# Row buffers filled with the fields' last rows ahead of the gathers, and a bound on each gather in place of clamped indices

### What does this kernel compute?

```python
fidx = jnp.arange(F)[None, :]
sp_emb = emb_tables[fidx, sp_input]          # (2048, 26, 32)
lin_vals = lin_tables[fidx, sp_input, 0]     # (2048, 26)
lin_output = ds_input @ lin_w.T + lin_b + jnp.sum(lin_vals, axis=1, keepdims=True)
s = jnp.sum(sp_emb, axis=1)
bi_pooled = 0.5 * (s * s - jnp.sum(sp_emb * sp_emb, axis=1))
x = jnp.concatenate([bi_pooled, ds_input], axis=1)
h = jax.nn.relu(x @ w1.T + b1)               # 45 -> 256
h = jax.nn.relu(h @ w2.T + b2)               # 256 -> 128
out = jax.nn.sigmoid(h @ fw.T + fb + lin_output)
```

### What does the change do?

The last row of each field is an additional input, `last`. At the start, SyncE's queue loads it broadcast to all partitions (`last_rows`), and fills the row buffers of tiles 1 and 2 and `end_rows` with the last rows of their fields. From tile 3 on, ScalarE copies the last rows into a buffer when the tile before in it is reduced (`refill`), and the gathers of the tile wait for that. Each gather has a bound, the last row of its field in the table: an index above it moves nothing, and the buffer keeps the last row there. Tile 0 is still clamped, to the one last row. From tile 1 on, an index is cut at 12,500, one above the table. The table in HBM has no additional rows. The scratch space for the descriptors is set to 4096 bytes a partition.

```diff
@@ -117,6 +117,14 @@
     SPLIT = GF[LAST] - 5
     END_PARTS = [range(SPLIT, GF[LAST] - 2), range(GF[LAST] - 2, GF[LAST] - 1), range(GF[LAST] - 1, GF[LAST])]
 
+    CUT_OF = [len([f for f, c in CUT if t in (c, c + 1)]) for t in range(TILES)]
+
+    FIRST_FILLS = RING - 1 + sum(CUT_OF[1:RING]) + 1
+
+    REFILL_AT = {j + 1: t + RING for j, t in TILE_AT.items()}
+    REFILL_AT[NJ - 4] = TILES - 1
+    assert sorted(REFILL_AT.values()) == list(range(RING, TILES)) and len(REFILL_AT) == TILES - RING
+
     def gathered_until(t):
 
         return 16 * sum(GF[u] for u in range(t % RING, t + 1, RING))
@@ -166,8 +174,7 @@
             return ctx.enter_context(nc.semaphore(name))
 
         field_base = sb("field_base", [P, F], i32)
-        last_row_i = sb("last_row_i", [P, 1], i32)
-        last_row = sb("last_row", [P, 1])
+        last_rows = sb("last_rows", [P, F * W])
         first_raw = sb("first_raw", [P, F + TILES], i32)
         first_wrap = sb("first_wrap", [P, F + TILES], i32)
         key_cat = sb("key_cat", [P, TILES], i32)
@@ -319,6 +329,18 @@
             sp.dma_start(linw_sb[:, :], linw).then_inc(weights_in, 16)
             sp.dma_start(dense_sb[:, :, :].rearrange("p t d -> p (t d)"), dense_cols).then_inc(weights_in, 16)
 
+            sp.dma_start(last_rows[:, :], last.broadcast_to([P, F * W])).then_inc(last_in, 16)
+            for t in range(1, RING):
+                n = CUT_OF[t]
+                for g in range(n):
+                    f = FIELDS[t][g]
+                    sp.dma_start(rows[t][:, g * W:(g + 1) * W], last[:, f * W:(f + 1) * W].broadcast_to([P, W])).then_inc(first_filled, 16)
+                sp.dma_start(rows[t][:, n * W:GF[t] * W],
+                             last[:, FIELDS[t][n] * W:].broadcast_to([P, (GF[t] - n) * W])).then_inc(first_filled, 16)
+            sp.dma_start(end_rows[:, :, BOTH],
+                         last[:, FIELDS[LAST][SPLIT] * W:].rearrange("o (f w) -> o f w", w=W).broadcast_to([P, GF[LAST] - SPLIT, W]),
+                         ).then_inc(first_filled, 16)
+
             sp.wait_ge(col_step, 8)
             sp.dma_start(codes_dram.rearrange("(r k) p -> r (k p)", k=2), col_code[:, :]).then_inc(codes_out, 16)
             sp.wait_ge(codes_out, 16)
@@ -351,7 +373,6 @@
         @block.gpsimd
         def _(pool):
             pool.iota(field_base[:, :], pattern=[[ROWS, F]], base=0, channel_multiplier=0).then_inc(made_ids, 1)
-            pool.iota(last_row_i[:, :], pattern=[[1, 1]], base=CATS - 1, channel_multiplier=APART_BY).then_inc(made_ids, 1)
             pool.iota(key_i[:, 0, :], pattern=[[P, CHUNKS]], base=0, channel_multiplier=1).then_inc(made_ids, 1)
             pool.iota(key_i[:, 1, :], pattern=[[-P, CHUNKS]], base=0, channel_multiplier=-1).then_inc(made_ids, 1)
             pool.iota(sub_i[:, :], pattern=[[1, J]], base=0, channel_multiplier=0).then_inc(made_ids, 1)
@@ -363,9 +384,11 @@
             for t in range(TILES):
                 if t < 2:
                     pool.wait_ge(idx_set, t + 1)
+                if 1 <= t < RING:
+                    pool.wait_ge(first_filled, 16 * FIRST_FILLS)
                 if t >= RING:
 
-                    pool.wait_ge(reduced, 2 * (t - RING + 1))
+                    pool.wait_ge(refilled, t - RING + 1)
                 pool.nop(nofuse=True)
                 for g in range(GF[t]):
                     n = sum(GF[:t]) + g
@@ -379,6 +402,7 @@
                     pool.indirect_dma_start(
                         out=to, out_offset=None, in_=table[:, :],
                         in_offset=bass.IndirectOffsetOnAxis(ap=row_idx[:, at:at + 1], axis=0),
+                        bounds_check=FIELDS[t][g] * ROWS + CATS - 1, oob_is_err=False,
                     ).then_inc(landed, 16)
 
         @block.vector
@@ -386,21 +410,21 @@
             def first_rows():
 
                 nc.vector.tensor_scalar(first_wrap[:, :], first_raw[:, :], 0, CATS, ALU.is_lt, ALU.mult).then_inc(key_step, 1)
+                dve.wait_ge(key_step, 1)
+                nc.vector.scalar_tensor_tensor(first_wrap[:, :], first_raw[:, :], CATS - 1, first_wrap[:, :], ALU.min,
+                                               ALU.add).then_inc(key_step, 1)
                 dve.wait_ge(key_step, 2)
-                nc.vector.scalar_tensor_tensor(first_wrap[:, :], first_raw[:, :], last_row[:, 0:1], first_wrap[:, :], ALU.min,
-                                               ALU.add).then_inc(key_step, 1)
-                dve.wait_ge(key_step, 3)
                 nc.vector.scalar_tensor_tensor(row_idx[:, 0:F], first_wrap[:, 0:F], 0, field_base[:, :], ALU.max,
                                                ALU.add).then_inc(idx_set, 1)
                 nc.vector.tensor_scalar(key_cat[:, :], first_wrap[:, F:], 0, CATS - 1, ALU.max, ALU.min).then_inc(key_step, 1)
-                dve.wait_ge(key_step, 4)
+                dve.wait_ge(key_step, 3)
                 nc.vector.tensor_scalar(key_hi[:, :], key_cat[:, :], 7, None, ALU.arith_shift_right).then_inc(key_step, 1)
                 nc.vector.tensor_scalar(key_lo[:, :], key_cat[:, :], P - 1, None, ALU.bitwise_and).then_inc(key_step, 1)
+                dve.wait_ge(key_step, 5)
+                nc.vector.tensor_scalar(key_hi[:, :], key_hi[:, :], MUL, None, ALU.mult).then_inc(key_step, 1)
                 dve.wait_ge(key_step, 6)
-                nc.vector.tensor_scalar(key_hi[:, :], key_hi[:, :], MUL, None, ALU.mult).then_inc(key_step, 1)
+                nc.vector.tensor_scalar(key_cat[:, :], key_hi[:, :], SHIFT, None, ALU.arith_shift_right).then_inc(key_step, 1)
                 dve.wait_ge(key_step, 7)
-                nc.vector.tensor_scalar(key_cat[:, :], key_hi[:, :], SHIFT, None, ALU.arith_shift_right).then_inc(key_step, 1)
-                dve.wait_ge(key_step, 8)
                 nc.vector.scalar_tensor_tensor(key_code[:, :], key_cat[:, :], P, key_lo[:, :], ALU.mult,
                                                ALU.add).then_inc(key_step, 1)
 
@@ -409,7 +433,7 @@
                 wrap = masked[1][:, :, :].rearrange("p t m -> p (t m)")[:, 0:TILES * F]
                 nc.vector.tensor_scalar(wrap, idx_raw[:, :], 0, CATS, ALU.is_lt, ALU.mult).then_inc(idx_step, 1)
                 dve.wait_ge(idx_step, 1)
-                nc.vector.scalar_tensor_tensor(idx_raw[:, :], idx_raw[:, :], last_row[:, 0:1], wrap, ALU.min,
+                nc.vector.scalar_tensor_tensor(idx_raw[:, :], idx_raw[:, :], CATS, wrap, ALU.min,
                                                ALU.add).then_inc(idx_step, 1)
                 dve.wait_ge(idx_step, 2)
                 nc.vector.scalar_tensor_tensor(
@@ -596,8 +620,7 @@
             nc.vector.memset(idle[:, :], 0.0).then_inc(made_idle, 1)
             nc.vector.memset(x_and_y[X_GAP, SAMPLES[F_G]], 0.0).then_inc(gaps_cleared, 1)
             nc.vector.memset(w1_sb[X_GAP, :], 0.0).then_inc(gaps_cleared, 1)
-            dve.wait_ge(made_ids, 5)
-            nc.vector.tensor_copy(last_row[:, :], last_row_i[:, :]).then_inc(key_step, 1)
+            dve.wait_ge(made_ids, 4)
             nc.vector.tensor_copy(key_of[:, :], key_i[:, 0, :]).then_inc(consts_made, 1)
             nc.vector.tensor_copy(minus_key[:, :], key_i[:, 1, :]).then_inc(consts_made, 1)
             nc.vector.memset(one[:, :], 1.0).then_inc(consts_made, 1)
@@ -769,6 +792,17 @@
                 act.wait_ge(gathered[t % RING], gathered_until(t))
                 square_rows(t, t, 0, GF[t])
 
+            def refill(t):
+
+                act.wait_ge(reduced, 2 * (t - RING + 1))
+                n = CUT_OF[t]
+                for g in range(n):
+                    f = FIELDS[t][g]
+                    nc.scalar.copy(rows[t % RING][:, g * W:(g + 1) * W], last_rows[:, f * W:(f + 1) * W])
+                end = SPLIT if t == LAST else GF[t]
+                f = FIELDS[t][n]
+                nc.scalar.copy(rows[t % RING][:, n * W:end * W], last_rows[:, f * W:(f + end - n) * W]).then_inc(refilled, 1)
+
             def square_sums(m):
                 w = COLS[m]
                 act.wait_ge(folded, m + 1)
@@ -828,6 +862,8 @@
             act.wait_ge(key_spread, 4)
             make_gates(1, 0, ACT_GATES[1])
             act.wait_ge(weights_in, 16 * 7)
+
+            act.wait_ge(last_in, 16)
 
             for j in range(NJ - 2):
                 if j in HIDDEN:
@@ -861,6 +897,8 @@
                     make_gates(j + 2, FIRST_ACT, ACT_GATES[j + 2])
                     relu2(HIDDEN[j])
                     sigmoid(HIDDEN[j])
+                if j in REFILL_AT:
+                    refill(REFILL_AT[j])
             square_picks(BLOCKS - 1, 0, 2)
             square_picks(BLOCKS - 1, 2, TB)
             square_sums(PAIR_G)
@@ -1136,7 +1174,8 @@
         "first": np.concatenate([sp[:P], np.ascontiguousarray(sp[:, 0].reshape(B // P, P).T)], axis=1),
         "sparse": np.ascontiguousarray(sp.reshape(B // P, P, F).transpose(1, 0, 2)).reshape(P, (B // P) * F),
```

(14 more changed lines are left out.)

### Where does the old version spend its time?

The page is one execution under the profiler, slowest core; times in us unless marked ns, Lnnn a source line. Parts: engine busy times, 40 slices in busy tenths (PEclk is TensorE's granted clock), DMA queues, the critical chain, the costliest instruction groups (busy, mean ns, idle before and its releaser), DMA issues.

```text
span 390.7 us, 5622 instructions
## 1 busy us (share of the span) xinstructions
PE 382.5 (98%) x1797; PEld 326.5 (84%) x1798; DVE 341.1 (87%) x385; ACT 272.4 (70%) x500; POOL 288.1 (74%) x309
## 2 busy tenths in 40 slices
PE   8999999999999999989999999999999989999997
PEld 5888888888888888878888888888888875767764
DVE  7989998989799997958999997875999999899853
ACT  6999967548697775836886683774986798671253
POOL 5877777777777777777777777777777777777770
PEclk9999999999999999999999999999999999999999
DMA  7541243122511611251124311241115111111110
GB/s 220 127 155 21 28 132 84 22 27 46 171 28 24 197 27 23 26 192 27 27 29 134 83 30 27 57 164 19 28 28 197 22 14 13 15 15 13 15 14 4
DMA packets 17725, 24.70 MB, mean 63 GB/s; under 512 B 6189, under 2 KB 16655, under 8 KB 16658
## 3 DMA queue, kind: packets, MB, share of 16 engines
q1 hardware_dynamic: 8160, 19.29, 15.2%
q0 software_dynamic: 9536, 5.05, 12.2%
HBM read 24.28 MB, written 0.05 MB: 62 GB/s over the span
## 4 chain that ended last, share of the span: by engine, by line
PE 80%; DVE 8%; issue 5%; ACT 3%; DMA 3%; DVEq 0%; ACTq 0%; POOLq 0%
PE cand L911 37%; PE cand L914 37%; DVE masked L499 2%; DMA stage<-tabs 2%; DVE low L486 1%; PE bank_b L958 1%; DVE gates L474 1%; ACT gates L737 1%; PE cand L958 1%; PE bank_b L968 1%; PE bank_b L974 1%; DMA rows<-table,row_idx 1%; DVE pick_sums L541 1%; PE cand L968 1%; DVE picks L507 1%
## 5 line engine op out<-in xcount | busy, mean ns | idle before, releaser
L379 POOL DMA_INDIRECT rows<-table,row_idx x293 | 282.2, 963 | 91.4 <-issue 70.1
L911 PE MATMUL cand<-high,gates 128*128 128x462 f32 x826 | 310.4, 376 | 1.3 <-DVE low L486 1.3
L914 PE MATMUL cand<-low,gates 128*128 128x462 f32 x826 | 307.9, 373 | 0.0
L911 PEld LDWEIGHTS cand<-high,gates 128*128 128x128 f32 x826 | 155.8, 189 | 26.8 <-issue 6.9
L914 PEld LDWEIGHTS cand<-low,gates 128*128 128x128 f32 x826 | 155.4, 188 | 18.6 <-issue 0.7
L507 DVE TENSOR_REDUCE picks<-masked 128x66 f32<-128x924 f32 x56 | 107.6, 1922 | 1.9
L737 ACT ACTIVATE gates<-distance,one 128x512 fp32r<-128x512 bf16 (+1 forms) x144 | 87.1, 655 | 0.0
L729 ACT ACTIVATE distance<-codes,minus_key 128x512 bf16<-128x512 f16 (+1 forms) x135 | 81.6, 654 | 0.1
L499 DVE TENSOR_TENSOR masked<-cand,mask 128x924 f32<-128x924 f32 x58 | 64.8, 1117 | 8.0 <-PE cand L914 7.3
L474 DVE TENSOR_SCALAR gates<-bank_a,key_of 128x512 fp32r<-128x512 f32 (+1 forms) x94 | 57.8, 668 | 0.0
L717 ACT COPY bank_b<-high 128x462 f32<-128x462 f32 x54 | 29.6, 549 | 32.3 <-DVE low L486 31.2
(11 more groups left out here) (115 smaller groups left out, 115.2 us busy)
## 6 DMA issues: line engine op xcount, KB each, us to landing
stage<-tabs SPq DMA_DIRECT2D x8, 1617.0 KB, 7.2
rows<-table,row_idx POOLq DMA_INDIRECT x293
codes<-codes_dram SPq DMA_DIRECT2D x23, 128.0 KB, 3.1
stage<-tabs SPq DMA_DIRECT2D x7, 231.0 KB, 4.8
codes<-codes_dram SPq DMA_DIRECT2D x9, 64.0 KB, 2.9
idx_raw<-sparse SPq DMA_DIRECT2D x1, 208.0 KB, 6.5
w_sb<-w2t SPq DMA_DIRECT2D x1, 128.0 KB
dense_sb<-dense_cols SPq DMA_DIRECT2D x1, 120.0 KB
```

Of the source, the lines that this page charges most:

```text
L379: pool.indirect_dma_start(out=to, out_offset=None, in_=table[:, :], in_offset=bass.IndirectOffsetOnAxis(ap=row_idx[:, at:at + 1], axis=0), ...
L911: first = nc.tensor.matmul(to, gate, high[f % 2][:, k, :], start=(k == 0), stop=False)
L914: last = nc.tensor.matmul(to, gate, low[f % 2][:, k, :], start=False, stop=(k == CHUNKS - 1))
```

### What were the times without the change?

| | |
|---|---|
| time, median of 3 runs | 390.75 us |
| the profiled execution | 392.42 us, span 390.7 us |
| TensorE (PE) busy | 382.5 us, 98% |
| VectorE (DVE) busy | 341.1 us, 87% |
| GpSimd (POOL) busy | 288.1 us, 74% |
| ScalarE (ACT) busy | 272.4 us, 70% |
| granted TensorE clock | full speed over the whole span |
| DMA of the gathers (software_dynamic) | 9536 packets, 5.05 MB, 12.2% of 16 engines |
| other DMA (hardware_dynamic) | 8160 packets, 19.29 MB, 15.2% |

### What was expected?

Either GpSimd's gathers or TensorE's matmuls could set the end, with 0.5 us between them. Unchanged gather pace, other additions mostly hidden and a slightly later start gave 391.3 us, without an itemised sum; range 389.8 to 399.5.

### What happened to the run time?

New time over old: 1.0395, so slower.

The changed kernel took 406.82 us, the median of 9 runs (404.86 to 407.56); the kernel before took 390.69 us in 10 runs (390.40 to 392.56). The ratio is 1.0395, 95% interval 1.0374 to 1.0416: slower by 16.1 us. The profiled execution has a span of 405.7 us, against 390.7.

The account below looks back on a forecast made before the run.

Parts of the forecast that it names:

- the gathers and TensorE end together: End of kernel: last gather ends at 381.79 us, TensorE takes up its products at 384.58; gathers have about 0.5 us to spare.
- the pace of a gather would be unchanged: Gathers on GpSimd: likeliest, a bound leaves their pace as it was, starts 1.25 us apart; kernel at 391.3 us.
- The way to the other side: Gathers on GpSimd: test or bound setting adds 0.03 us each, 298 x 0.03 - 0.5 = 8.4 us, 399 us; slower 0.44.
- an additional instruction of GpSimd's sequencer hides in the gap of 0.30 us: Between gathers: an instruction such as one setting the bound should hide, as 61 gathers released by TensorE waits show the same gap.
- rows left out gain next to nothing: Gathers' landing: rows beyond the table are not moved, shortening it; TensorE still sets the end, gaining at most some tenths.
- the refills hide on ScalarE: ScalarE: thirteen copies of 690 ns each, about 9 us, expected hidden on an engine idle for 118 us.
- the loads at the start hold back the codes by a few us: Kernel start: six more loads, 1.2 MB, may delay the codes by a few us; TensorE is then still at its first blocks.

### Why was the prediction wrong?

The main cause: a bound on an indirect gather lengthens it by 53 ns on GpSimd (944 to 997 ns, medians; 50 ns on average), whether or not an index lies beyond it, and 298 of them issued back to back set the end of the kernel. The last gather ended 14.65 us later than before. With one bound, set once and never reached, added to the kernel before, the time went from 391.66 to 406.11 us: 14.5 of the 16.1 us. With the bounds taken off the changed kernel, and its indices cut so that none lies beyond the table, a gather was back at 944 ns and the kernel at 392.94 us, 1.0028 of the kernel before: what the change adds besides the bounds costs about 1.3 us (0.4 to 1.8). What happens inside a gather in the 53 ns the runs don't show.

Where the prediction stood:

- That the gathers and TensorE end together, with 0.5 us to spare: right, and it is why a small number became a large one. With the bound on the first 152 gathers only, the kernel took 400.42 us, about half of the loss; with the bounds kept and twelve gathers left out it took 390.41. And 298 x 0.050 - 0.5 = 14.4 us, close to the 14.5 of the bound alone.
- That the pace of a gather would be unchanged in the likeliest case: this is the step that failed. The prediction said that no row showed what a test of 128 indices costs, and then put the term at zero in its forecast of 391.3 us. A gather with a bound takes 53 ns longer.
- The way to the other side was the mechanism that came, with its size too small: it was priced at 0.03 us a gather, 399 us. The measured cost was 0.050 to 0.053 us, 14.4 to 15.3 us in all by the same sum, or 405 to 406 us. The 0.03 came from no row, and the range ended at 399.5 us, just above what it gives.
- That an additional instruction of GpSimd's sequencer hides in the gap of 0.30 us: right. The changed kernel has a register move for the bound ahead of each gather; 298 such moves added alone to the kernel before gave 391.06 us against 391.66.
- That rows left out gain next to nothing: right. With no index beyond a bound the gathers moved 5.05 MB instead of 1.59, and the ratio to before was 1.0400 instead of 1.0395. The interval of either is over 0.2% wide to each side, so some tenths of a us can't be seen.
- That the refills hide on ScalarE, at 690 ns each: right, 661 ns for the larger copy of each, 8.6 us in all, with a second small one of 0.2 us beside it, in part overlapped; ScalarE's busy time grew by 9.0 us.
- That the loads at the start hold back the codes by a few us, with TensorE still at its first blocks: right for the codes, not quite for what follows. ScalarE waited 2.7 us for the first codes and took them at 22.34 us instead of 19.46. TensorE was busy through all of 20 to 40 us in both kernels, but from 40 to 60 us it was busy 19.24 us after and 20.00 before. All that is left of the change without the bounds cost 1.3 us (0.4 to 1.8) where 0.6 had been forecast. Which part of it, the runs don't tell; some may belong to the run without bounds alone, where the last gathers' rows landed 3.0 us after issue instead of 2.3.

The profile's own numbers of a gather are its time on GpSimd, not that of its rows. The Trainium skill, page "Perfetto Trace Analysis", section "Per-instruction lifecycle: what the profiler-reported window actually captures", says that the recorded end of such a DMA is when the last DSP has made its descriptors, not when the data have moved. By that the trace agrees: moving 31% of the bytes (1.59 of 5.05 MB) left the 997 ns as they were, and in the changed kernel's chain of waits the rows of tile 14's last gather landed 2.38 us after its start, 1.4 us after its recorded end. The page "DMA: Bandwidth & Descriptors" of the Trainium skill, in its section "Anatomy of one DMA — SWDGE (gpsimd) path", calls the making of descriptors small beside a fixed part of about 2.0 us. The landing of 2.38 us is not far from that fixed part, but 1.00 us of it is the gather's time on GpSimd, which is not small beside it; and for 298 in a row it is the 944 or 997 ns on GpSimd and the gap of 0.30 us that set the time. Here the measurement decides.

### What carries over to other kernels?

Where an engine issues the same instruction back to back for the whole kernel and has next to no time to spare at its end, count the instructions first: an option that adds some tens of ns to each costs their sum, wherever in the kernel they are. Moving less data did not pay for it here. Ask of such an option what it costs when it does nothing; one kernel with a bound that is never reached answers it. And when a cost that no row shows is multiplied by hundreds and has half a microsecond of slack, the range has to be set by the multiplier, not by a guess of the cost: with 298 gathers, each 10 ns are 3 us. If a bound is needed, fewer gathers on GpSimd bring the time back. Twelve fewer made up for it here, but their rows were simply left out; what it costs to bring them another way was not measured.

### What did the runs show of the hardware?

- A bound on an indirect gather of 128 rows of 132 bytes: 944 to 997 ns on GpSimd (940 to 992 for the shortest), the same with no index beyond it (997) and with one register set once (1000).
- Rows beyond the bound are not moved, but the queue's count of packets stays: 9536 with 1.59 MB and with 5.05 MB. Its share of the DMA engines' time fell from 20.7% to 4.4% between these two.
- The same 5.05 MB took 20.7% to 22.4% of the DMA engines' time in the three kernels that clamp to the one last row, and 9.5% to 12.2% in the three where each of the 128 partitions clamps to another copy of it; the last five gathers landed 3.0 to 3.1 us after issue there and 2.3 to 2.4 us here (the middle ones). No run took these copies away alone, and the time of the kernel didn't show it.
- A register move ahead of each gather costs no time that the trace shows: starts 1.25 us apart with and without.
- A late gather shows on TensorE in two ways: it stands, and behind the longer stand (2.76 us before 172.85 us, 2.85 us before 376.94 us) it is granted a lower clock for some us (0.66 from 170 to 180 us, 0.55 to 0.60 from 376 to 384 us), with products starting 0.39 us apart instead of 0.21. Together with the time in which it stands, this is how the 15 us appear on TensorE; they are not added to it, as the run with twelve gathers fewer shows.
